# Two layer norms as one, an output norm in two instructions, and the last denominators by a matmul

### What is the reference?

```python
x = x + _L0_xattn_ref(_layernorm(x), ctx, ctx, ...)     # stage 1
x = x + _L0_attn_ref(_layernorm(x), gamma, ...)         # stage 2
x = x + _L0_ffn_ref(_layernorm(x), ln_w, ln_b, ...)     # stage 3
x = x + _L1_xattn_ref(_layernorm(x), ctx, g_x, b_x, ...)# stage 4
x = x + _L1_attn_ref(_layernorm(x), ...)                # stage 5
x = x + _L1_ffn_ref(_layernorm(x), ...)                 # stage 6

def _L0_xattn_ref(...):                 # its end
    out = softmax(scores) @ V           # here as (exp @ V) / denominators
    out = out @ Wo + bo
    x = out + Qp
    return (x - mu) / sqrt(var + 1e-5) * ln_gamma + ln_beta

def _L0_attn_ref(x, ...):               # its start: a second norm, of the normed x
    xn = (x - mu) * rsqrt(var + 1e-5) * gamma

def _L0_ffn_ref(h, ...):                # a second norm too, and the first one's result is added:
    normed = (h - mu) * rsqrt(var + 1e-5) * w + b
    return h + moe(normed)              # h is the already normed x
```

### What was edited?

Where two norms follow one another, only the first one's moments are taken. The second norm sees mean 0 and variance v/(v+eps), so both scales together are (v(1+eps) + eps^2)^(-1/2): one multiply-add and one power. Where the first norm's result must be kept, its scale (v+eps)^(-1/2) is worked out beside it, and x is updated by `keep_first` behind the scaling of y. The output norm of stage 1 becomes (mixed - mean) * gamma, and then that times the root plus x. For the last batch a matmul with a 0/1 matrix, `placing`, puts each head's denominators beside its outputs in PSUM in place of the eight DMAs. The transposes of y of the first three token tiles stand one iteration earlier (step 6 for 7).

```diff
@@ class NextNorm
-    def moments(self, dve, t, k=0):
+    def moments(self, dve, t):
         stats, aggr, _ = self.core.next_work
-        if k:
-            dve.wait_ge(self.normed[0], t + 1)
-        dve.bn_stats(stats[:, t, :], (self.core.y if k else self.core.x)[:, t, :]).then_inc(self.statted[k], 1)
-        dve.wait_ge(self.statted[k], t + 1)
-        dve.bn_aggr(aggr[:, t, :], stats[:, t, :]).then_inc(self.aggred[k], 1)
+        dve.bn_stats(stats[:, t, :], self.core.x[:, t, :]).then_inc(self.statted, 1)
+        dve.wait_ge(self.statted, t + 1)
+        dve.bn_aggr(aggr[:, t, :], stats[:, t, :]).then_inc(self.aggred, 1)
...
+        if self.inner:
+            pool.tensor_scalar(rstd[:, at], aggr[:, t, 1:2], 1.0 + EPS, EPS * EPS, ALU.mult, ALU.add).then_inc(self.eps_added, 1)
+        else:
+            pool.tensor_scalar(rstd[:, at], aggr[:, t, 1:2], EPS, None, ALU.add).then_inc(self.eps_added, 1)
+        pool.wait_ge(self.eps_added, t + 1)
+        pool.tensor_tensor(rstd[:, at], rstd[:, at], self.core.minus_half[:, 0:1], ALU.pow).then_inc(self.rooted, 1)
+        if self.keep:
+            kept = self.core.next_kept
+            pool.tensor_scalar(kept[:, at], aggr[:, t, 1:2], EPS, None, ALU.add).then_inc(self.kept_added, 1)
+            pool.wait_ge(self.kept_added, t + 1)
+            pool.tensor_tensor(kept[:, at], kept[:, at], self.core.minus_half[:, 0:1], ALU.pow).then_inc(self.kept_rooted, 1)
...
+    def scale(self, dve, t):
+        dve.wait_ge(self.rooted, t + 1)
+        dve.tensor_scalar(self.core.y[:, t, :], self.core.x[:, t, :], aggr[:, t, 0:1], rstd[:, t:t + 1], ALU.subtract, ALU.mult)\
+           .then_inc(self.normed, 1)
+
+    def keep_first(self, dve, t):
+        dve.wait_ge(self.kept_rooted, t + 1)
+        dve.tensor_scalar(self.core.first_normed[:, :], x, aggr[:, t, 0:1], kept[:, t:t + 1], ALU.subtract, ALU.mult).then_inc(self.first, 1)
+        dve.wait_ge(self.first, t + 1)
+        dve.tensor_tensor(x, x, self.core.first_normed[:, :], ALU.add).then_inc(self.kept_x, 1)
@@ stage 1, sync
-                move_denominators(B - 1)
@@ stage 1, tensor
+                def place_denominators(guards):
+                    misc_free(guards)
+                    pe.wait_ge(out_taken, B)
+                    pe.wait_ge(setup.sem, setup.at("placing"))
+                    pe.matmul(psM, placing[:, :], o[:, B - 1, :], start=True, stop=True).then_inc(misc.done("d"), 1)
...
-                    for t in at_out(i, 7):
+                    for t in at_out(i, 6):
                         turn_next(t, done)
...
+                place_denominators(G2)
                 project_out(TT - 1, G2)
@@ stage 1, vector
                 def out_norm(t):
+                    dve.wait_ge(ln.sem, ln.at("aggr", t))
+                    dve.scalar_tensor_tensor(mixed[:, t, :], mixed[:, t, :], aggr[:, t, 0:1], gam[:, :], ALU.subtract, ALU.mult)\
+                       .then_inc(ln.done("scaled"), 1)
+
+                def residual(t):
                     dve.wait_ge(ln_root.sem, ln_root.at("root", t))
-                    dve.tensor_scalar(mixed[:, t, :], mixed[:, t, :], aggr[:, t, 0:1], rstd[:, t:t + 1], ALU.subtract, ALU.mult)\
-                       .then_inc(ln.done("zeroed"), 1)
-                    dve.wait_ge(ln.sem, ln.at("zeroed", t))
-                    dve.tensor_tensor(mixed[:, t, :], mixed[:, t, :], gam[:, :], ALU.mult).then_inc(ln.done("scaled"), 1)
...
-                    dve.tensor_tensor(core.x[:, t, :], core.x[:, t, :], mixed[:, t, :], ALU.add).then_inc(ln.done("x"), 1)
+                    dve.scalar_tensor_tensor(core.x[:, t, :], mixed[:, t, :], rstd[:, t:t + 1], core.x[:, t, :], ALU.mult, ALU.add)\
+                       .then_inc(ln.done("x"), 1)
...
+                    if i == 6:
+                        rows16 = lambda m: m.rearrange("p (q j) -> p q j", j=2 * HD)
+                        dve.tensor_copy(rows16(placing[:, :]), rows16(core.ident[:, :])[:, :, HD:HD + 1].to_broadcast([P, HQ, 2 * HD]))\
+                           .then_inc(setup.done("placing"), 1)
                 take_out(B - 1)
-                normalise(B - 1)
+                dve.wait_ge(misc.sem, misc.at("d"))
+                dve.reciprocal(od[:, B - 1, :], psM).then_inc(misc_taken.done("d"), 1)
+                multiply(B - 1, misc_taken.sem, misc_taken.at("d"))
@@ stage 2, vector, in the loop
                     if i >= 1:
                         after.scale(dve, i - 1)
                     take_o(i, 1)
                     if i >= 1:
-                        after.moments(dve, i - 1, 1)
-                after.scale(dve, TT - 2, 1)
+                        after.keep_first(dve, i - 1)
                 residual(TT - 1)
                 dve.wait_ge(added, TT)
                 after.moments(dve, TT - 1)
                 after.scale(dve, TT - 1)
-                after.moments(dve, TT - 1, 1)
-                after.scale(dve, TT - 1, 1)
+                after.keep_first(dve, TT - 1)
@@ stage 3, vector, at the end
                 if after:
-                    for half in range(2):
-                        for t in range(2 * half, 2 * half + 2):
-                            after.scale(dve, t)
-                        for t in range(2 * half, 2 * half + 2):
-                            after.moments(dve, t, 1)
                     for t in range(TT):
-                        after.scale(dve, t, 1)
+                        after.scale(dve, t)
```

More of the change, by code:

```diff
@@ L89, in __init__ @@
         self.next_work = (sb("next_stats", [P, TT, 6]), sb("next_aggr", [P, TT, 2]), sb("next_rstd", [P, TT]))
+        self.next_kept, self.first_normed = sb("next_kept", [P, TT]), sb("first_normed", [P, D])
         self.next_gamma, self.next_beta = sb("next_gamma", [P, DC]), sb("next_beta", [P, DC])
@@ L127, in __init__ @@
         self.gamma, self.beta, self.keep = inner or (None, None, False)
-        self.last = 1 if inner else 0
+        self.inner = inner is not None
         self.loads = DC * sum(name is not None for name in (self.gamma, self.beta))
-        each = lambda name: [core.sem(f"{tag}_{name}{k}") for k in range(self.last + 1)]
-        self.statted, self.aggred, self.eps_added, self.rooted, self.normed = [each(n) for n in
+        self.statted, self.aggred, self.eps_added, self.rooted, self.normed = [core.sem(f"{tag}_{n}") for n in
             ("statted", "aggred", "eps_added", "rooted", "normed")]
+        self.kept_added, self.kept_rooted, self.first = [core.sem(f"{tag}_{n}") for n in ("kept_added", "kept_rooted", "first")]
         self.loaded, self.kept_x = core.sem(f"{tag}_loaded"), core.sem(f"{tag}_kept_x")
@@ L140, in load @@
                     .then_inc(self.loaded, 16)
-    def moments(self, dve, t, k=0):
+    def moments(self, dve, t):
         stats, aggr, _ = self.core.next_work
-        if k:
-            dve.wait_ge(self.normed[0], t + 1)
-        dve.bn_stats(stats[:, t, :], (self.core.y if k else self.core.x)[:, t, :]).then_inc(self.statted[k], 1)
-        dve.wait_ge(self.statted[k], t + 1)
-        dve.bn_aggr(aggr[:, t, :], stats[:, t, :]).then_inc(self.aggred[k], 1)
-    def root(self, pool, t, k=0):
-        _, aggr, rstd = self.core.next_work
[L153 to L156, removed]
@@ L158, in scale @@
-    def scale(self, dve, t, k=0):
-        _, aggr, rstd = self.core.next_work
[L160 to L165, removed]
+        dve.bn_stats(stats[:, t, :], self.core.x[:, t, :]).then_inc(self.statted, 1)
@@ new lines, in moments, with root @@
+        dve.wait_ge(self.statted, t + 1)
+        dve.bn_aggr(aggr[:, t, :], stats[:, t, :]).then_inc(self.aggred, 1)
+    def root(self, pool, t):
+        _, aggr, rstd = self.core.next_work
+        at = slice(t, t + 1)
+        pool.wait_ge(self.aggred, t + 1)
+        if self.inner:
[9 more added lines that the diff above has]
+            pool.tensor_tensor(kept[:, at], kept[:, at], self.core.minus_half[:, 0:1], ALU.pow).then_inc(self.kept_rooted, 1)
@@ new lines, in scale @@
+    def scale(self, dve, t):
+        _, aggr, rstd = self.core.next_work
+        dve.wait_ge(self.rooted, t + 1)
+        dve.tensor_scalar(self.core.y[:, t, :], self.core.x[:, t, :], aggr[:, t, 0:1], rstd[:, t:t + 1], ALU.subtract, ALU.mult)\
+           .then_inc(self.normed, 1)
+    def keep_first(self, dve, t):
+        _, aggr, _ = self.core.next_work
+        x, kept = self.core.x[:, t, :], self.core.next_kept
+        dve.wait_ge(self.kept_rooted, t + 1)
+        dve.tensor_scalar(self.core.first_normed[:, :], x, aggr[:, t, 0:1], kept[:, t:t + 1], ALU.subtract, ALU.mult).then_inc(self.first, 1)
+        dve.wait_ge(self.first, t + 1)
+        dve.tensor_tensor(x, x, self.core.first_normed[:, :], ALU.add).then_inc(self.kept_x, 1)
@@ L167, in turn @@
     def turn(self, pe, t, ps):
-        pe.wait_ge(self.normed[self.last], t + 1)
+        pe.wait_ge(self.normed, t + 1)
         for c in range(DC):
@@ L330, in stage_l0_cross @@
         att = sb("att", [P, BLK, B, N])
```

(56 more changed lines are left out.)

### What did one profiled run look like?

One profiled execution on the slowest core, in us unless ns is written; L12 is line 12 of the kernel. 1 busy time (PEld: TensorE's weight loads), 2 busy tenths in 40 slices (PEclk: granted clock), 3 DMA queues, 4 the chain that ended last, 5 costly groups with the idle time before them and its releaser, 6 DMA issues. The chain is left out here.

```text
span 1561.7 us, 40206 instructions
## 1 busy us (share of the span) xinstructions
PE 1386.1 (89%) x16477; PEld 1053.0 (67%) x16477; DVE 1018.4 (65%) x2380; ACT 761.9 (49%) x1417; POOL 273.1 (17%) x400
## 2 busy tenths in 40 slices
PE   6999999958967797799999999999999898875798
PEld 5787878834654773467777777777776445665697
DVE  6676766635757847767868768787733336758964
ACT  5676767614326524454555555555553144434521
POOL 3223232203221002020311213122100012110000
PEclk9999999968988998999999999999999999987999
DMA  4113311001025320011212021121104020215400
GB/s 139 50 51 114 93 50 50 7 8 42 15 95 179 113 88 18 16 33 36 47 29 60 16 52 42 32 47 29 22 1 141 22 54 17 79 54 164 161 2 15
DMA packets 93807, 89.17 MB, mean 57 GB/s; under 512 B 47176, under 2 KB 75276, under 8 KB 93628
## 3 DMA queue, kind: packets, MB, share of 16 engines
q1 hardware_dynamic: 93628, 86.61, 19.2%
HBM read 71.86 MB, written 0.52 MB: 46 GB/s over the span
## 5 line engine op out<-in xcount | busy, mean ns | idle before, releaser
L2936 ACT ACTIVATE y<-l1x_psS_loop 128x512 f32<-128x512 f32 (+1 forms) x208 | 124.1, 597 | 216.3 <-PE l1x_psS_loop L2887 211.9
L2901 PE MATMUL l1x_psO_loop<-l1x_c,l1x_eh 128*128 128x193 f16 (+1 forms) x832 | 206.3, 248 | 0.0
L2905 PE MATMUL l1x_psO_loop<-l1x_c,l1x_el 128*128 128x193 f16 (+1 forms) x832 | 206.2, 248 | 0.0
L2903 PE MATMUL l1x_psO_loop<-l1x_c,l1x_eh 128*128 128x192 f16 (+1 forms) x832 | 205.6, 247 | 0.0
L2981 DVE TENSOR_TENSOR l1x_el<-y,l1x_eh 128x512 f16<-128x512 f32 (+1 forms) x208 | 141.5, 683 | 68.1 <-ACT l1x_eh L2937 66.2
L2974 DVE TENSOR_REDUCE l1x_tops<-l1x_psM_loop 128x4 f32<-128x512 f32 (+1 forms) x182 | 120.7, 669 | 54.0 <-PE l1x_psM_loop L2864 53.4
L2887 PE MATMUL l1x_psS_loop<-l1x_qAh,region 128*128 128x512 f16 (+1 forms) x416 | 125.3, 383 | 3.0 <-ACT l1x_eh L2937 1.7
L2937 ACT ACTIVATE l1x_eh<-l1x_psS_loop 128x512 f16<-128x512 f32 (+1 forms) x208 | 123.0, 591 | 0.0
L691 ACT ACTIVATE l0x_e<-l0x_psS,l0x_rn 128x1024 f32<-128x1024 f32 x104 | 110.6, 1110 | 11.8 <-PE l0x_psS L562 9.5
L2608 POOL TENSOR_SCALAR l1x_rstd<-l1x_aggr 128x1 f32<-128x1 f32 x91 | 30.2, 332 | 406.3 <-DVE l1x_aggr L2598 405.9
L2864 PE MATMUL l1x_psM_loop<-region,l1x_qAh 128*128 128x128 f16 (+1 forms) x728 | 98.4, 217 | 0.0
(11 more groups left out here) (502 smaller groups left out, 3886.5 us busy)
## 6 DMA issues: line engine op xcount, KB each, us to landing
region<-in_c_l_experts SPq DMA_DIRECT2D x32, 512.0 KB, 4.6
region<-in_c_l_experts SPq DMA_DIRECT2D x36, 384.0 KB, 3.9
region<-in_c_ctx SPq DMA_DIRECT2D x8, 672.0 KB, 4.9
l0x_cA<-in_c_ctxT SPq DMA_DIRECT2D x24, 192.0 KB, 2.5
l0x_cB<-in_c_ctxT SPq DMA_DIRECT2D x48, 96.0 KB, 2.6
region<-in_c_ctx SPq DMA_DIRECT2D x8, 576.0 KB, 4.3
l0x_cA<-in_c_ctxT SPq DMA_DIRECT2D x8, 256.0 KB, 2.8
l0x_cB<-in_c_ctxT SPq DMA_DIRECT2D x16, 128.0 KB, 3.5
```

The source lines that it names most:

```text
L2901: pe.matmul(psO[:, o:o + VW], eh[0:keys, e, cols], ch[0:keys, s, n, ONE:LO], start=first, stop=False, skip_group_check=True)
L2903: pe.matmul(psO[:, o + 1:o + VW], eh[0:keys, e, cols], cl[0:keys, s, n, :], start=False, stop=False, skip_group_check=True)
L2905: ins = pe.matmul(psO[:, o:o + VW], el[0:keys, e, cols], ch[0:keys, s, n, ONE:LO], start=False, stop=(n == KT - 1), skip_group_check=True)
L2936: act.activation(e32[0:keys, c, :], ps, ACT.Exp)
```

### How fast was the old version?

| | before |
|---|---|
| median of 3 executions | 1566.07 us (1565.09 to 1568.07) |
| profiled execution | 1563.87 us |
| its span | 1561.7 us |
| busy in the span: PE | 1386.1 us (89%) |
| DVE | 1018.4 us (65%) |
| ACT | 761.9 us (49%) |
| POOL | 273.1 us (17%) |
| mean granted TensorE clock, share of full speed | 0.946 |

### Faster or slower?

Faster: a run takes 1.2% less time than it did.

| | before | after |
|---|---|---|
| median | 1566.18 us (1565.09 to 1568.07, 4 executions) | 1547.7 us (1546.85 to 1548.88, 4 executions) |
| ratio | | 0.9881, 95% interval 0.9864 to 0.9898 |
| profiled execution, its span | 1563.87 us, 1561.7 us | 1548.14 us, 1546.1 us |
| busy in the span: PE | 1386.1 us | 1385.0 us |
| DVE | 1018.4 us | 1008.9 us |

The kernel became 18.5 us faster by these medians. TensorE's busy time is nearly the same, and VectorE is relieved of 9.5 us; most of the time went where VectorE, GpSimd, DMAs and TensorE had been waiting for one another.

What follows compares the result with a forecast made beforehand. Stage ends 1 to 3, where nothing overlaps, were taken to bound the gain: 8.3 + 2.9 + 3.7 + 0.3 = 15.2 us, the 0.3 from stage 1's loop, so 1566.1 becomes 1551 us, between 1547.5 and 1554.5 us.

Steps and rivals of the forecast that it cites:

- the three ends: Ends of stages 1, 2 and 3: nothing overlaps there, so what is cut comes off the time nearly one for one.
- Denominators by a matmul: Stage 1's end: VectorE's 6.22 us idle for DMAs becomes one matmul with two hand-overs, some 0.9 us; 5.3 us saved.
- Output norm: Stage 1's end: gamma multiplication moves into GpSimd's 1.00 us root; two of three 0.4 us instructions leave the path, 0.9 us.
- The second norm at stage 1's end: Stage 1's end: everything from scaling y to scaling it again goes, 2.1 us saved.
- At stage 2's end: The scale stands 2.4 us earlier; keeping x needs a second root and two instructions, hidden behind transposes and their eviction.
- At stage 3's end: Only four scalings remain, 1.4 us and perhaps a short wait for the last root; 3.7 us saved.
- Less for VectorE in the loops: Stage 2's loop: some 0.3 us a tile less before next scores, 0.5 us in all; stage 1's loop: fewer instructions, 0.3 us.
- The clock's bonus after a shorter idle time: Stage 1's output projection: TensorE's clock may stay high after shorter idle, saving up to 1.8 us beyond the sum.
- The way to the other side: Earlier transposes hold TensorE in stage 1, kept x holds stage 2's loop: over 18 us, 1570 us; slower given 0.02.

### Why was the prediction right, and what its terms measured?

The forecast was 1551 us, between 1547.5 and 1554.5 us, from 15.2 us of savings; measured were 1547.7 us, near the low edge, and 18.5 us. The mechanism held at the three ends; the 0.8 us forecast for the loops are not shown. That the terms of the three ends came so close together, 14.4 us forecast and 14.26 us measured, is in part luck, as one term was 0.35 us too high and another 0.26 us too low.

**The main cause** of the gain is that waits and small instructions went from the ends of stages 1, 2 and 3, where one token tile passes alone from engine to engine and a barrier follows. The traces before and after show 7.93, 2.66 and 3.67 us less there, 14.26 us. Made alone, the merged norm took 8.45 us off these ends, the matmul for the denominators 5.25 us and the two-instruction output norm 0.56 us: 14.26 us, so the parts add up and don't get in each other's way. (With the output norm alone the end shrank by 0.94 us, but 0.38 us of them are the bias matmul at a higher granted clock.) Their medians, against 1563.89 us for the kernel before on the same chip, were 1554.39, 1558.74 and 1562.89 us.

**Denominators by a matmul, forecast 5.3 us: right.** VectorE's wait for the eight DMAs, 6.22 us, became 0.96 us for a matmul with two hand-overs, 5.26 us less.

**Output norm, forecast 0.9 us: right in mechanism, mis-sized.** It gave 0.55 us in the whole change and 0.56 us alone. The forecast counted on GpSimd's root, an addition and a power, to take its 1.00 us of wait as before. But VectorE's multiplication by gamma now runs beside the addition of epsilon, and that 128x1 addition took 0.51 us in place of 0.22 us; the power after it started 0.60 us after it and not 0.30 us. VectorE's two instructions also take 0.48 us each where the ones they replace took 0.41 to 0.43 us. The Trainium skill, GPSIMD Engine Reference, section "Specifications", says that GpSimd shares its SBUF interfaces with VectorE and is in contention with VectorE instructions that have two SBUF inputs. This instruction has two (mixed and gamma), and every trace that has it agrees. The traces show a wait rather than a slower addition: it ended 0.08 us after VectorE's instruction, as did all 40 additions of the kernel before that started beside a two-input instruction in stage 4 (0.27 to 0.60 us), while the 14 beside one that reads PSUM took 0.22 us.

**The second norm at stage 1's end, forecast 2.1 us: right** (2.14 us alone). **At stage 2's end, forecast 2.4 us: 2.66 us**, with the kept x hidden behind transposes and eviction as forecast: it ends at 457.27 us, the eviction at 457.26 us. Of the extra 0.26 us, 0.19 us lie in a shorter way from the last scaling to the next stage's first matmul (3.21 us for 3.40 us): the two transposing matmuls took 0.41 us at a granted clock of 1.00, in place of 0.66 us at 0.50. **At stage 3's end, forecast 3.7 us: 3.67 us.**

**Less for VectorE in the loops, forecast 0.5 us in stage 2 and 0.3 us in stage 1: not shown.** Stage 1's loop was 0.39 us shorter, but it was so by the same amount with only the denominators or only the merged norm changed, and by 0.27 us with only the output norm. Stage 2 was 2.1 us shorter, yet with the denominators alone changed, its own code untouched, it was 3.8 us shorter, at a granted clock of 0.89 for 0.86. With the merged norm alone it took 114.5 us, also at 0.89, so at an equal clock no gain is seen. What the loops gained by themselves is lost in that.

**The clock's bonus after a shorter idle time, up to 1.8 us, kept outside the sum: it didn't come there.** After 2.40 us of idle the output projection took the same 3.75 us as after 9.06 us, in the whole change and with the matmul alone. A small one came where it wasn't forecast, at stage 2's end: the last two transposing matmuls ran at the full clock after 2.43 us of idle and at the half clock after 4.90 us, in all three kernels with the merged norm and in none of the three without it. That the shorter idle time is the reason is likely, not shown: 2.40 us in front of the output projection did not do it.

**The way to the other side, over 18 us: it didn't come either.** It had the earlier transposes hold TensorE and the kept x hold stage 2's loop. With the transposes put back one iteration later stage 1's loop took 294.79 us, against 294.78 us, and stage 2 became no longer with the kept x.

**Why 18.5 us and not 15.2 us.** No stretch of the traces holds the 3 us more, and most of them seem to lie in the executions of the kernel before. Its first four had a median of 1566.18 us; of 15 later ones, median 1563.89 us, 12 lay below the lowest of those four, and so did the traced one (1563.87 us), so the two traced spans differ by only 15.6 us. The first comparison has an interval of 16.0 to 21.3 us and excludes 15.2 us. A second build of the whole change, with only the ineffective step put back, was compared with the 15: 1550.69 us, 14.4 us less by its ratio, with an interval of 10.9 to 17.7 us. Both intervals allow 16.0 to 17.7 us. What differs most from one traced execution to another is how long TensorE is granted 1.2 GHz in place of 2.4 GHz: stage 5, which the change doesn't touch, took 211.0 us at a mean granted clock of 0.93 and 217.6 us at 0.91, and the wait for the last store differed by 1.8 us between two traces; the kernel before alone spread from 1561.56 to 1569.28 us. The Trainium skill, TensorE: Matmul & The Clock Gate, section "What's actually happening", says that the number of matmuls run at the half clock varies between executions of the same kernel; the spread of stage 5 agrees. That the small groups of executions fell apart in this way is the likely reason for the 3 us, and not proven: the timed executions without a trace show no clock by stage.

### What carries over to other kernels?

At a seam where a barrier follows, sum the idle gaps and instructions of the last tile in order: removals there came off one for one here and added up, while the same removal in a loop may not be seen at all. Moving the denominators across partitions by a 0/1 matmul into PSUM held VectorE for 0.96 us, two hand-overs and a matmul, where eight small DMAs held it for 6.22 us. Work that VectorE does while it waits for GpSimd can hold GpSimd up when it reads two inputs from SBUF: the multiplication by gamma cost 0.3 us of the 0.9 us expected in this way. When a change of 1% is measured on a kernel whose TensorE clock comes and goes, compare the stretches between fixed instructions before explaining the last microseconds of the total.

### What did the runs show of the hardware?

GpSimd's addition on 128x1 elements took 0.51 us while VectorE ran an instruction with two SBUF inputs of 128x256, in every kernel that has this pair, and 0.22 us in the kernel before with VectorE idle; beside such an instruction it ended 0.08 us after VectorE's did. The same instructions of a stage took 114.2 us at a mean granted clock of 0.89 and 118.0 us at 0.86, with equal work. The place in a stretch where the clock rose moved too: a pair of bias matmuls behind the same eight matmuls took 1.22 us in the kernel before and 0.83 us with only the output norm changed, though the new instructions of that token tile come after them.
